# Routed pairs of two groups written out as one run of 46, in place of two loops with a seam between them

### Which function is being tuned?

```python
def _L0_ffn_ref(x, router_w, rms_w, w1, w2, rms_w_s, w1_s, w2_s):
    # 14 routed experts, top 2 of them for each row, 2 shared experts, hidden size 256
    gates = softmax(xf @ router_w)
    top_v, top_i = top_k(gates, 2)
    masked = zeros.at[rows, top_i].set(top_v); masked = masked / (masked.sum(-1) + 1e-9)
    routed = vmap(_ffn)(rms_w, w1, w2)             # rmsnorm * rw, then silu(h @ W1) @ W2
    routed_out = einsum('end,ne->nd', routed, masked)
    shared = vmap(_ffn)(rms_w_s, w1_s, w2_s).sum(0)
    return routed_out + shared

x = x + 0.5 * _L0_ffn_ref(layernorm(x), ...)
x = x + _L0_attn_ref(layernorm(x), w_qkv, w_proj)
x = x + 0.5 * _L0_ffn_ref(layernorm(x), ...)
```

### What was edited?

The loops and the split by group are taken out of the pair code of all four engines and of SyncE's loads. The 46 pairs of an FFN are numbered q = 0 to 45 and written out as one run, with the same lookahead throughout, so also across the end of group 0: TensorE transposes two pairs ahead and forms the hidden rows one pair ahead, VectorE copies weights three pairs ahead, SyncE waits for the scatters of a group just ahead of the load of its first pair. All addresses are constants. `ADD_AT[0]` becomes [8, 9, 12, 13], and the first part of the gathered rows, left out before, is added at pair 8 of group 1; the second moves to pair 9.

```diff
@@ -46,8 +46,7 @@
 PAIRS = (RTILES + 1) // 2
 RTILES = 2 * PAIRS
 RS = 16
-UNROLL = 4
-LOOPS = (5, 2)
+WEIGHTS = 4
 ROUTED = GROUPS * PAIRS
 
 BLOCK = 4
@@ -219,7 +218,7 @@
 RANKS_AT = (4, 6)
 
 
-ADD_AT = ([7, 8, 12, 13], [9, 10, 15, 16, 21, 22])
+ADD_AT = ([8, 9, 12, 13], [9, 10, 15, 16, 21, 22])
 GATHER_FIRST = 18
 STATS_PAIRS = [10, 14]
 NORMED_AT = 16
@@ -638,26 +637,20 @@
             def pairs(f):
                 o = ffn[f]
 
-                def load(r, i, k):
-
-                    q0 = r * PAIRS + k
-                    if k >= 2 or r:
-
-                        sp.wait_ge(o.pt, UNROLL * i + q0 - 1)
+                def load(q):
+
+                    r, k = q // PAIRS, q % PAIRS
+                    if k == 0:
+                        for s, count in moved(MOVES * SCATTERS[GROUPS * f + r], MOVES):
+                            sp.wait_ge(s, count)
+                    if q >= 2:
+
+                        sp.wait_ge(o.pt, q - 1)
                     rows = sorted_x[r].rearrange("(j t p) d -> j p t d", p=P, t=2)
-                    sp.dma_start(xld[q0 % 2][:, :, :], rows[bass.ds(UNROLL * i + k, 1)].rearrange(
-                        "j p t d -> (j p) t d")).then_inc(o.xl[q0 % 2], 16)
-
-                for r in range(GROUPS):
-                    for s, count in moved(MOVES * SCATTERS[GROUPS * f + r], MOVES):
-                        sp.wait_ge(s, count)
-                    load(r, 0, 0)
-                    load(r, 0, 1)
-                    with sp.Fori(0, LOOPS[r]) as i:
-                        for k in range(UNROLL):
-                            load(r, i, k + 2)
-                    for k in range(UNROLL * LOOPS[r] + 2, PAIRS):
-                        load(r, 0, k)
+                    sp.dma_start(xld[q % 2][:, :, :], rows[k]).then_inc(o.xl[q % 2], 16)
+
+                for q in range(ROUTED):
+                    load(q)
 
             constant_rows()
             write_bias()
@@ -959,56 +952,45 @@
...
-                for r in range(GROUPS):
-                    bring(r, 0, 0)
-                    bring(r, 0, 1)
-                    pair_tanh(r, 0, 0)
-                    bring(r, 0, 2)
-                    with act.Fori(0, LOOPS[r]) as i:
-                        for k in range(UNROLL):
-                            pair_tanh(r, i, k + 1)
-                            out_rows(r, i, k)
-                            bring(r, i, k + 3)
-                            store(r, i, k)
-                    for k in range(UNROLL * LOOPS[r], PAIRS):
-                        if k + 1 < PAIRS:
-                            pair_tanh(r, 0, k + 1)
-                        out_rows(r, 0, k)
-                        if k + 3 < PAIRS:
-                            bring(r, 0, k + 3)
-                        store(r, 0, k)
-                        if prologue and r == GROUPS - 1 and k in PROLOGUE_PAIRS:
-                            use(None, 0, PROLOGUE_PAIRS.index(k), START[PROLOGUE_PAIRS.index(k)][3])
+                def pair_tanh(q):
+                    act.wait_ge(o.h, shared + q + 1)
+                    nc.scalar.activation(th[q % 2], ps_h[q % 2], ACT.Tanh, scale=0.5).then_inc(o.t, 1)
+
+                def out_rows(q):
+                    act.wait_ge(o.used, RING + shared + q + 1)
+
+                    act.wait_ge(o.ys[q % 2], 16 * (q // 2 + 1))
+                    nc.scalar.activation(ysb[q % 2].rearrange("p t d -> p (t d)"),
+                                         ps_y[q % 2][:, 0:2 * D], ACT.Copy).then_inc(o.ye, 1)
+
+                def store(q):
+
+                    act.wait_ge(o.ye, 2 + q + 1)
+                    rows = sorted_y[q // PAIRS].rearrange("(j t p) d -> j p t d", p=P, t=2)
+                    act.dma_start(rows[q % PAIRS], ysb[q % 2][:, :, :]).then_inc(o.ys[q % 2], 16)
+
+                bring(0)
+                bring(1)
+                pair_tanh(0)
+                bring(2)
+                for q in range(ROUTED):
+                    if q + 1 < ROUTED:
+                        pair_tanh(q + 1)
+                    out_rows(q)
+                    if q + 3 < ROUTED:
+                        bring(q + 3)
+                    store(q)
+                    if prologue and q - PAIRS in PROLOGUE_PAIRS:
+                        i = PROLOGUE_PAIRS.index(q - PAIRS)
+                        use(None, 0, i, START[i][3])
 
                 for m in range(late_units):
                     tanh(late + m)
@@ -1354,51 +1336,44 @@
...
+                def pair_weights(q):
+
+
+                    r, k = q // PAIRS, q % PAIRS
+                    both = dve.value_load(pair_e[r][0:1, k:k + 1], min_val=0, max_val=EXPERTS * E_ROUTED - 1)
                     es = both % EXPERTS, both // EXPERTS
 
-                    dve.wait_ge(o.used, RING + shared + UNROLL * i + q0 - UNROLL + 1)
+                    dve.wait_ge(o.used, RING + shared + q - WEIGHTS + 1)
                     for a in range(2):
-                        last = nc.vector.tensor_copy(w12c[q0 % UNROLL][:, a:a + 1, :],
+                        last = nc.vector.tensor_copy(w12c[q % WEIGHTS][:, a:a + 1, :],
                                                      w12[:, bass.ds(es[a], 1), :])
                     last.then_inc(o.w1, 1)
 
-                def pair_activations(r, i, k):
-                    q0 = r * PAIRS + k
-                    dve.wait_ge(o.used, RING + shared + UNROLL * i + q0 - 1)
-                    activations(shared + UNROLL * i + q0, q0 % 2)
-
-                for r in range(GROUPS):
-                    for k in range(UNROLL - 1):
-                        pair_weights(r, 0, k)
-                    with dve.Fori(0, LOOPS[r]) as i:
-                        for k in range(UNROLL):
-                            pair_activations(r, i, k)
-                            pair_weights(r, i, k + UNROLL - 1)
-                    for k in range(UNROLL * LOOPS[r], PAIRS):
-                        pair_activations(r, 0, k)
-                        if k + UNROLL - 1 < PAIRS:
-                            pair_weights(r, 0, k + UNROLL - 1)
-                        if r == GROUPS - 1:
-                            for i in range(len(ADD_AT[f])):
-                                if ADD_AT[f][i] == k:
-                                    add_part(f, 0, i)
-                        if prologue and r == GROUPS - 1 and k in STATS_PAIRS:
-
-                            at = STATS_PAIRS.index(k) * BT // len(STATS_PAIRS)
-                            statistics(at, BT // len(STATS_PAIRS), at, mva)
-                            if k == STATS_PAIRS[-1]:
-                                dve.drain().then_inc(s_mv, 1)
-                        if prologue and r == GROUPS - 1 and k == NORMED_AT:
-                            normed(0)
-                        if prologue and r == GROUPS - 1:
-                            for kind, part in PARTS_AT_PAIR.get(k, ()):
-                                first_parts(kind, part)
+                def pair_activations(q):
+                    dve.wait_ge(o.used, RING + shared + q - 1)
+                    activations(shared + q, q % 2)
+
+                for q in range(WEIGHTS - 1):
+                    pair_weights(q)
+                for q in range(ROUTED):
+                    pair_activations(q)
+                    if q + WEIGHTS - 1 < ROUTED:
+                        pair_weights(q + WEIGHTS - 1)
+                    k = q - PAIRS
+                    if k in ADD_AT[f]:
+                        add_part(f, 0, ADD_AT[f].index(k))
+                    if prologue and k in STATS_PAIRS:
+
+                        at = STATS_PAIRS.index(k) * BT // len(STATS_PAIRS)
+                        statistics(at, BT // len(STATS_PAIRS), at, mva)
+                        if k == STATS_PAIRS[-1]:
+                            dve.drain().then_inc(s_mv, 1)
+                    if prologue and k == NORMED_AT:
+                        normed(0)
+                    if prologue:
+                        for kind, part in PARTS_AT_PAIR.get(k, ()):
+                            first_parts(kind, part)
+
                 def late_unit(m):
                     shared_activations(late + m)
                     if m >= NH and m % NH == (1 if f or m < HOLE_UNITS else 0):
@@ -1761,40 +1736,37 @@
...
+                def pair_transposes(q):
+                    pe.wait_ge(o.xl[q % 2], 16 * (q // 2 + 1))
+                    if q >= 2:
+                        pe.wait_ge(o.pe, q - 1)
                     for t in range(2):
-                        last = nc.tensor.transpose(ps_tp[q0 % 2][:, t * P:(t + 1) * P], xld[q0 % 2][:, t, :],
+                        last = nc.tensor.transpose(ps_tp[q % 2][:, t * P:(t + 1) * P], xld[q % 2][:, t, :],
                                                    ident[:, :])
                     last.then_inc(o.pt, 1)
 
...
@@ -1805,28 +1777,24 @@
...
-                for r in range(GROUPS):
-                    pair_transposes(r, 0, 0)
-                    pair_transposes(r, 0, 1)
-                    pair_hidden(r, 0, 0)
```

(96 more changed lines are left out.)

### Where does the old version spend its time?

One profiled execution on the slowest core, in us unless ns is written; L12 is line 12 of the kernel. 1 busy time (PEld: TensorE's weight loads), 2 busy tenths in 40 slices (PEclk: granted clock), 3 DMA queues, 4 the chain that ended last, 5 costly groups with the idle time before them and its releaser, 6 DMA issues.

```text
span 1029.2 us, 20505 instructions
## 1 busy us (share of the span) xinstructions
PE 914.4 (89%) x6961; PEld 566.8 (55%) x6961; DVE 753.8 (73%) x1816; ACT 498.9 (48%) x817; POOL 399.5 (39%) x479
## 2 busy tenths in 40 slices
PE   3598989888888999999999999999999985999885
PEld 2466988654333444544444445445453354999753
DVE  5776768658885778897788877887878257767655
ACT  1122655521254566656665665666656722556421
POOL 6666654544650500002201014018400666635564
PEclk9688999999697999999999999999999986999998
DMA  9612545354120132400423003303000102545422
GB/s 298 215 53 90 174 141 152 103 159 104 41 50 3 54 80 47 95 4 8 123 49 83 15 2 102 78 23 73 3 4 2 40 26 77 167 147 160 127 77 64
DMA packets 84252, 85.25 MB, mean 83 GB/s; under 512 B 11732, under 2 KB 73444, under 8 KB 81700
## 3 DMA queue, kind: packets, MB, share of 16 engines
q1 hardware_dynamic: 50842, 55.08, 20.0%
q0 software_dynamic: 8192, 16.79, 5.8%
q10 hardware_dynamic: 25132, 12.26, 4.0%
HBM read 52.48 MB, written 37.45 MB: 87 GB/s over the span
## 4 chain that ended last, share of the span: by engine, by line
PE 49%; DMA 21%; DVE 11%; issue 7%; POOL 4%; ACT 3%; DVEq 2%; POOLq 2%; SPq 0%; ACTq 0%
PE banks L1897 10%; PE banks L1867 9%; PE banks L1880 9%; DMA region_c<-sorted_y,pos 9%; DMA region_a<-sorted_y,pos 5%; DMA region_b<-sorted_y,pos 4%; PE banks L1783 3%; PE banks L1796 3%; DVE nmax L1446 3%; PE banks L1883 2%; PE banks L1870 2%; ACT work L1078 2%; PE banks L1697 1%; DVE nmax_late_keys L1446 1%; PE banks L1659 1%
## 5 line engine op out<-in xcount | busy, mean ns | idle before, releaser
L1078 ACT ACTIVATE work<-banks 128x1024 f32<-128x1024 f32 (+3 forms) x384 | 300.6, 812 | 219.7 <-PE banks L1883 167.8
L1446 DVE TENSOR_REDUCE nmax<-banks 128x1 f32<-128x512 f32 (+3 forms) x432 | 271.7, 665 | 53.7 <-PE banks L1870 27.0
L1867 PE MATMUL banks<-ks,qs 75*128 75x512 bf16 (+3 forms) x576 | 177.6, 339 | 9.8 <-DVE nmax L1446 7.0
L1880 PE MATMUL banks<-qs,ks 78*128 78x512 bf16 (+3 forms) x576 | 156.2, 333 | 9.3 <-DMA qs<-m_scr 6.0
L1897 PE MATMUL banks<-work,vaug 128*9 128x512 f32 (+3 forms) x1536 | 161.7, 493 | 0.0
L807 POOL DMA_INDIRECT sorted_x<-region_b,pos x112 | 111.1, 992 | 116.8 <-DVEq L1252 63.0
L1294 DVE SCALAR_TENSOR_TENSOR work<-work,banks 128x512 f32<-128x512 f32 x156 | 106.3, 685 | 65.0 <-ACT work L974 31.9
L1446 DVE TENSOR_REDUCE nmax_late_keys<-banks 128x1 f32<-128x384 f32 (+3 forms) x176 | 109.4, 638 | 42.2 <-PE banks L1870 37.7
L1867 PEld LDWEIGHTS banks<-ks,qs 75*128 75x128 bf16 x576 | 55.7, 99 | 128.2 <-DVE nmax L1446 67.0
L1796 PE MATMUL banks<-region_c,work 128*128 128x128 f32 x736 | 98.7, 277 | 8.3 <-DVE work L1294 8.3
L1783 PE MATMUL banks<-xTp,region_c 128*128 128x128 f32 x736 | 100.7, 282 | 5.3 <-issue 4.3
(11 more groups left out here) (188 smaller groups left out, 1224.7 us busy)
## 6 DMA issues: line engine op xcount, KB each, us to landing
xld<-sorted_x SPq DMA_DIRECT2D x92, 128.0 KB
sorted_y<-ysb ACTq DMA_DIRECT2D x92, 128.0 KB
qs<-q_scr SPq DMA_DIRECT2D x36, 192.0 KB
ks<-k_scr SPq DMA_DIRECT2D x36, 192.0 KB
q_scr<-qp SPq DMA_DIRECT2D x15, 256.0 KB
region_c<-q_scr SPq DMA_DIRECT2D x12, 192.0 KB
region_c<-k_scr SPq DMA_DIRECT2D x12, 192.0 KB
k_scr<-kp SPq DMA_DIRECT2D x9, 256.0 KB
```

Source lines behind the costliest of these rows:

```text
L1078: nc.scalar.activation(pT[s % 2][pair][:, :, 0:w], ps_s[pair][:, :, 0:w], ACT.Exp).then_inc(s_e, 1)
L1446: nc.vector.tensor_reduce(dst, ps_in_turn[SLOT["bank", u * NB + n]][:, 0:len(pieces) * w].rearrange("p (h j) -> p h j", j=w), axis=AXX, op ...
L1867: last = mm(dst, qs[g][0:PASS1_ROWS, h, it * P:(it + 1) * P], ks[g][0:PASS1_ROWS, h, j0:j0 + w], start=True, stop=not diagonal)
L1880: last = mm(ps_s[pair][:, j, 0:w], ks[g][:, h, jt * P:(jt + 1) * P], qs[g][:, h, i0:i0 + w], start=True, stop=not diagonal)
```

### How long did it take before?

| what | value |
|---|---|
| time, median of 3 (lowest to highest) | 1032.39 us (1026.4 to 1032.7) |
| profiled execution: time, span | 1030.95 us, 1029.2 us |
| TensorE (PE) busy | 914.4 us, 89% |
| VectorE (DVE) busy | 753.8 us, 73% |
| ScalarE (ACT) busy | 498.9 us, 48% |
| GpSimd (POOL) busy | 399.5 us, 39% |
| chain that ended last, by engine | PE 49%, DMA 21%, DVE 11%, issue 7%, POOL 4%, ACT 3% |
| of it, gathers (`region_c`, `region_a`, `region_b` <- `sorted_y`,pos) | 9%, 5%, 4% |
| pairs of the first FFN | about 95 to 201 us |
| pairs of the second FFN | about 866 to 970 us |
| granted TensorE clock, mean | 0.951 |

### What was predicted before the run?

Where the change acts, TensorE was taken to set the pace, with pairs following at 2.0 us. From 1032.4 us, +5 for the first FFN and -0.5 for the second gave 1037 us, range 1028 to 1045.

### What happened to the run time?

The edit cost 1.4% of the run time.

The changed kernel takes 1044.74 us (median of 10 runs, 1039.55 to 1048.89) against 1030.42 us before (10 runs, 1025.44 to 1035.53). The ratio is 1.014, 95% interval 1.011 to 1.017: 14.3 us slower. The prediction said 1037, which is 4.6 us above the 1032.4 that it started from: the direction, and a third of the size. That 1044.7 lies just inside its range of 1028 to 1045 owes something to luck, since the kernel before measures 1030.4 here and not 1032.4. A loss of over 1% had a chance of 0.15 in it.

A forecast was written before the change was run, and what follows sets the result against it.

The forecast's parts named there:

- loop control is off the path: Pair loops: TensorE sets the pace, pairs follow each other at 2.0 us, so loop control lies off the path.
- the restored add: VectorE in the first FFN: 1.3 us for adding the first part of the gathered rows, mostly hidden.
- The first FFN, forecast at +5 us: End of group 0: TensorE waits for pair 23's rows until 142.62, group 0's last store comes about 5.4 us later; +5 us.
- The second FFN, forecast at 0 to -1 us: Seam closes, group 1 gains about 3 us, but 64 serial gathers behind group 0's last store (+0.2) set the end.
- The way to the other side: Group 1's scatters land earlier, both seams close, gathers meet less traffic: up to 4 us per FFN; over 1% faster, chance 0.06.

### Why was the prediction right on the way and wrong on the size?

**The main cause.** In the changed kernel TensorE transposes group 1's first pair before it computes group 0's last two, and that pair's rows can't be loaded until the last scatter of group 1 has landed. TensorE, which runs in order, waited 6.04 us for them in the first FFN and 2.91 us in the second, and group 0's last stores and all its gathers waited behind it. With group 0 finished first again, the code still written out, the kernel took 1031.5 us instead of 1044.7, and its ratio to the kernel before fell from 1.014 to 1.0025 (0.9996 to 1.0054); with group 1's pairs reading rows that were already there, 1031.0 us. About half of the loss is this order by itself (loops kept, order changed: 1035.8 us, ratio 1.0064). The rest most likely comes from the order together with scatters that are issued later in straight code: a wait of the same lateness put into the looped kernel with the new order gave 1043.8 us, ratio 1.0108 (1.0076 to 1.0141; the kernel before took 1033.3 us beside it). Its interval overlaps that of the order alone (1.0035 to 1.0093), so this part is less firm than the first.

**That loop control is off the path, and that the restored add (the first part of the gathered rows, left out before) hides: right.** The add put into the looped kernel alone measured a ratio of 1.000 (0.9975 to 1.0025). Written-out code with the old order measured no gain.

**The first FFN, forecast at +5 us: right mechanism, somewhat too small.** The forecast was that TensorE would stand until group 1's first rows come, and hold back group 0's last store by 5.4 us. The order there is worth about 0.7%, 7 us (1.014 less 1.007, some 5 us uncertain), which alone wouldn't contradict 5; the trace shows where the sum was short. The forecast had the rows at 142.62 us and group 0's last products ending near 146.7; they came at 143.40 and ended at 149.0 (147.95 + 1.06). Two terms were missing, 2.3 us together: the last scatter was issued 1.1 us later by the clock of the trace (138.85 against 137.72), and after the idle time TensorE ran at a granted clock of 0.59 over about 4 us, so that eight matmuls took 1.92 us instead of 1.06. Gathers then began 7.0 us later, and VectorE's wait for the sixteenth grew from 0.74 to 4.77 us. The forecast also had TensorE reach the transposes at 136.6 us; that is where the products ahead of them start in the kernel before (136.65), and they end some 0.9 us later. Since the wait ends with the rows, this changed nothing.

**The second FFN, forecast at 0 to -1 us: the step that failed.** The forecast had group 1's first rows land at 912.6 us, "just as TensorE asks for them", so at no margin, and took the margin as it stood in the kernel before; group 0's last store was to move by 0.2 us. With loops that holds: with the order alone changed TensorE didn't wait there in the profiled execution, and the gathers began 0.4 us later after the first pair than before. In straight code the last scatter is issued 42.5 to 44.5 us after the first pair, with loops 39.4 to 41.1. In the changed kernel TensorE waited 2.91 us, then ran at a clock of 0.57 over 4 us, and the 64 serial gathers that set the end began 5.9 us later than the shift carried over from the first FFN. Of this, 4.3 us are the later issue of group 0's last store (927.24 against 917.00 us, less the 5.9 carried over) and 1.6 us its landing, 4.1 instead of 2.5 us after its issue. Putting back the old order in the first FFN alone left a ratio of 1.007 (1.0036 to 1.0103), against 1.0025 with it back in both: 4.6 us, some 5 uncertain, for a term booked as a gain of up to 1.

**What was left out of the sum altogether: straight code has to be fetched.** While group 1's scatters run, three packets of instruction queue 8, 16 KB each (0.92 MB by 56), go by in the changed kernel instead of one, in the first FFN and again in the second. All six coincide with gaps of 2.5 to 3.5 us between scatters that otherwise follow at 1.3 to 2.1 us, and before, the two packets coincide with the two gaps, each of 2.7 us. A packet's time is 3.8% of sixteen engines over 2 us, so 1.2 us of one engine (0.038 x 16 x 2).

The trace's record of landings, sixteen increments for each transfer, shows how the two hang together. Of the scatter that the gap from 116.95 to 120.18 us waits for, fifteen of sixteen increments were in by 118.13 and the last at 119.92, with a packet moved from 117.48 to 118.55; at the gap from 133.21 to 136.16 these were 134.44 and 135.89, with a packet from 133.24 to 134.45. The last store of group 0 in the second FFN had fifteen in by 929.69 and the last at 931.30, with a packet from 928.92 to 930.12: those are its 1.6 us. Packets of instruction queue 14 (8 KB) stand at such gaps too: in the traces of the eight kernels that were run, a packet of one queue or the other was under way in each of the 33 gaps over 2.2 us (the added wait apart). Loops have three to five of these packets in such a stretch, straight code seven. No run took the packets away, so that they cause the gaps is read from this timing and not from an experiment.

The Trainium skill, "DMA: Bandwidth & Descriptors", section "Queues, rings and completion order", says that each DMA engine takes turns between its queues packet by packet, and section "Why a DMA increments its semaphore by 16 and not by 1" that a transfer counts as landed only when all sixteen engines are done; the late sixteenth increments agree. That lateness of this size costs time is what the looped kernel with the late scatters says (1.0108 against 1.0064, the intervals overlapping). Whether straight code costs anything more by itself stays open: 1.0025 and 1.0019 were measured for the two straight kernels without TensorE's early wait, neither told from 1.

**The way to the other side, both seams (TensorE's pauses between the groups) closed for about 1025 us: it wouldn't have come.** With group 1's pairs reading rows that were already there both seams were closed, and the kernel took 1031.0 us (ratio 1.0019, 0.9992 to 1.0046). The pairs' 4 us were given back when VectorE waited 5.76 us for the gathers. The gathers of the first FFN don't hang on the pairs there: GpSimd's first gather follows its last scatter by 7.5 to 7.7 us whenever the stores are in time.

### What carries over to other kernels?

Before software pipelining is carried across a boundary, ask for each operation that moves ahead whether its input can exist by then, and what stands behind it on the same in-order engine: a gap between two groups costs only its own length, while a wait moved ahead of the first group's last results holds back everything that hangs on those results. A forecast that two events coincide is not a term of zero: here a delay on one side cost in full and an advance gained nothing, so price the late side. Count the fetch of written-out code as DMA traffic beside transfers that are waited for one by one, and compare it with what the loop control costs on the path, which here was nothing that could be measured.

### What did the runs show of the hardware that was not expected?

- In every profiled execution of the four straight kernels the last of 32 serial scatters came later than in the three looped ones without an added wait, by 1.0 to 3.5 us in the first FFN and 1.4 to 5.1 us in the second, with only 56 packets of queue 8 in the whole run instead of 50.
- One instruction packet of 16 KB took 0.9 to 1.7 us beside the pairs, and transfers beside one had fifteen of their sixteen increments in and the last 1.5 to 1.8 us later (118.13 and 119.92; 134.44 and 135.89; 929.69 and 931.30 us), so that whatever waited for the transfer waited for that.
- After a wait of 2.9 us TensorE ran at about half its clock over the next 4 us (granted 0.57, against 1.00 ahead of the wait); after 6.0 us it was 0.59. After a wait of 1.7 us, in the kernel with the old order in the first FFN alone, and in the stretch without a wait it stayed at 1.00.
- GpSimd shows the same 5.35 us without a recorded cause (5.35 us of "issue" in the chain of four kernels, 5.46 in that of a fifth) between a short memset and the first gather of the first FFN. It is why those gathers follow the last scatter by 7.5 us however early the stores are. What it is, no run here shows.
